# Second attention of a five-layer token mixer: position products of both batches in one pass, a third of the squares on VectorE

### What is the reference?

```python
q = silu(x @ Wq + bq); k = silu(x @ Wk + bk); v = silu(x @ Wv + bv); u = x @ Wu + bu
idx = S - 1 + jnp.arange(S)[None, :] - jnp.arange(S)[:, None]
rel = pos_w[idx]
pos_attn = jnp.einsum('nm,bmd->bnd', rel, v)                  # position products
...
scores = jnp.einsum('bhnd,bhmd->bhnm', qh, kh) / jnp.sqrt(jnp.float32(hd))
scores = jnp.where(causal[None, None], scores * scores, 0.0)   # squares
self_attn = jnp.einsum('bhnm,bhmd->bhnd', jax.nn.silu(scores), vh)
a = jnp.concatenate([self_attn, pos_attn], axis=-1)            # then layer norm, u * a @ Wf, relu, + x
```

### What does the change do?

The position products of both batches are made in one pass: `v2p` now holds SiLU of v of batch 0 and batch 1 side by side (64 + 64 columns), so that 16 products into `pp[2]` take the place of 32. They are issued between the first four projections. ACT copies the sum to `pos2` in two halves, and in the first pair of each batch two products with a 0/1 matrix `perm` place a batch's 64 rows in its accumulator and start it. In units with `u % 3 == 2` the square is made by DVE: a copy from PSUM to `g2`, then a product of that copy with the PSUM tile; the factor 1/16 goes into the SiLU's scale. DVE issues unit `u`'s square ahead of unit `u-2`'s mask.

```diff
+    into = 2 * D2 * (np.arange(C) // D2) + D2 + np.arange(C) % D2
+    put("perm", np.concatenate([(p[:, None] // C == b) & (into[p % C][:, None] == p[None, :]) for b in range(B)], axis=1))
...
-        v2p = l2("v2p", [P, NB * B, HEADS, 2 * D2])
+        v2p = l2("v2p", [P, NB * B, C])
+        pos2 = l2("pos2", [P, N])
...
+        def squared2(eng, u):
+
+            if u % 3 == 2:
+                eng.wait_ge(S("l2_sqd"), u // 3 + 1)
+            else:
+                eng.wait_ge(S("l2_sq"), u - u // 3 + 1)
...
-            nc.gpsimd.memset(v2p[:, :, :, :], 0.0).then_inc(S("l2_zero"), 1)
...
-                    pe.wait_ge(S("l2_sq"), u - 1)
+                    squared2(pe, u - 2)
...
-            def l2_positions(b, a, m):
+            def l2_positions(a, m):
 
                 o = N - P - m * P + a
-                mm(acc2[b][:, a:a + HALF], v2p[:, m * B + b, :, :].rearrange("p h d -> p (h d)"), relp[:, o:o + HALF], start=(m == 0), stop=False,
-                   skip_group_check=True)
+                i = mm(pp[2][:, a:a + HALF], v2p[:, B * m:B * m + B, :].rearrange("p b c -> p (b c)"), relp[:, o:o + HALF], start=(m == 0), stop=(m == NB - 1))
+                if m == NB - 1:
+                    i.then_inc(S("l2_pos"), 1)
 
             for t in range(NT2):
                 l2_proj(t)
+                if t == 0:
+                    pe.wait_ge(S("l2_v"), 1)
+                    pe.wait_ge(S("ld_relp"), 16)
+                if t < NT2 - 2:
+                    for m in range(NB // 2):
+                        l2_positions(t // 2 * HALF, NB // 2 * (t % 2) + m)
             for w in range(B * NP2 + 1):
                 if w < B * NP2:
                     b, k = divmod(w, NP2)
                     l2_scores(2 * w)
+                    if w == 0:
+                        pe.wait_ge(S("l2_pev"), 2)
                     l2_scores(2 * w + 1)
                     if k == 0:
 
                         pe.wait_ge(S("l2_silu"), NT2 * (b + 1))
-                        if b == 0:
-                            pe.wait_ge(S("l2_v"), 2)
-                            pe.wait_ge(S("ld_relp"), 16)
-                    for a, m in POS2[len(POS2) * k // NP2:len(POS2) * (k + 1) // NP2]:
-                        l2_positions(b, a, m)
+                        for a in range(0, N, HALF):
+                            mm(acc2[b][:, a:a + HALF], K("perm")[:, b * P:b * P + P], pos2[:, a:a + HALF], start=True, stop=False, skip_group_check=True)
                     if w in STEP2:
                         l2_proj(STEP2[w])
                 if w:
+                    if w == 1:
+                        pe.wait_ge(S("l2_v"), 2)
                     l2_pv(2 * w - 2)
                     l2_pv(2 * w - 1)
...
-            act.wait_ge(S("l2_zero"), 2)
-            for j, t in enumerate((v2h, v2p)):
-                A_(t[:, :, :, D2 * j:D2 * j + D2], v2b.rearrange("p n (h d) -> p n h d", d=D2), ACT.Silu).then_inc(S("l2_v"), 1)
+            act.wait_ge(S("l2_zero"), 1)
+            A_(v2p[:, :, :], v2b, ACT.Silu).then_inc(S("l2_v"), 1)
+            A_(v2h[:, :, :, 0:D2], v2b.rearrange("p n (h d) -> p n h d", d=D2), ACT.Silu).then_inc(S("l2_v"), 1)
 
             def l2_silu(t):
                 b, n, h = TASKS2[t]
 
             for t in range(NT2):
                 l2_silu(t)
+                if t >= NT2 - 2:
+                    a = (t - NT2 + 2) * HALF
+                    act.wait_ge(S("l2_pos"), t - NT2 + 3)
+                    A_(pos2[:, a:a + HALF], pp[2][:, a:a + HALF], ACT.Copy).then_inc(S("l2_pev"), 1)
...
-                    act.wait_ge(S("l2_s"), u + 1)
-                    if u >= 4:
-                        act.wait_ge(S("l2_pv"), u - 3)
-                    A_(g2[:, u % 4, :, 0:z - a], pp[1 + u % 2][:, :].rearrange("p (j n) -> p j n", j=2)[:, :, 0:z - a], ACT.Square,
-                       scale=float(D2) ** -0.5).then_inc(S("l2_sq"), 1)
+                    if u % 3 < 2:
+                        act.wait_ge(S("l2_s"), u + 1)
+                        if u >= 4:
+                            act.wait_ge(S("l2_pv"), u - 3)
+                        A_(g2[:, u % 4, :, 0:z - a], pp[1 + u % 2][:, :].rearrange("p (j n) -> p j n", j=2)[:, :, 0:z - a], ACT.Square,
+                           scale=float(D2) ** -0.5).then_inc(S("l2_sq"), 1)
                     if u % 2 == 0 and u // 2 - 1 in STEP2:
                         l2_silu(STEP2[u // 2 - 1])
                 if u >= 1:
                     w = u - 1
                     b, hp, m, a, z = U2[w]
-                    act.wait_ge(S("l2_sq"), w + 1)
-                    A_(g2[:, w % 4, :, 0:z - a], g2[:, w % 4, :, 0:z - a], ACT.Silu).then_inc(S("l2_gate"), 1)
+                    squared2(act, w)
+                    A_(g2[:, w % 4, :, 0:z - a], g2[:, w % 4, :, 0:z - a], ACT.Silu, scale=1.0 / D2 if w % 3 == 2 else 1.0).then_inc(S("l2_gate"), 1)
...
-            for u in range(len(U2)):
-                if diagonal2(u):
-
-                    dve.wait_ge(S("l2_gate"), u + 1)
-                    nv.tensor_tensor(g2[:, u % 4, :, 0:P], g2[:, u % 4, :, 0:P], bc(K("causal"), 1, 2), ALU.mult).then_inc(S("l2_mask"), 1)
+
+            def l2_square(u):
+
+                b, hp, m, a, z = U2[u]
+                dve.wait_ge(S("l2_s"), u + 1)
+                if u >= 4:
+                    dve.wait_ge(S("l2_pv"), u - 3)
+                t = pp[1 + u % 2][:, :].rearrange("p (j n) -> p j n", j=2)[:, :, 0:z - a]
+                g = g2[:, u % 4, :, 0:z - a]
+                link(nv.tensor_copy(g, t))
+                nv.tensor_tensor(g, g, t, ALU.mult).then_inc(S("l2_sqd"), 1)
+            for u in range(len(U2) + 2):
+                if u < len(U2) and u % 3 == 2:
+                    l2_square(u)
+                if u > 1 and diagonal2(u - 2):
+                    w = u - 2
+                    dve.wait_ge(S("l2_gate"), w + 1)
+                    nv.tensor_tensor(g2[:, w % 4, :, 0:P], g2[:, w % 4, :, 0:P], bc(K("causal"), 1, 2), ALU.mult).then_inc(S("l2_mask"), 1)
```

More of the change, by code:

```diff
@@ L112 @@
 for _n, _w in (("ident", P), ("pair", P), ("krow", 1), ("bones", P), ("pair64", P), ("ones2", 2), ("causal", P), ("id2", P),
-               ("ones128", P), ("cmask", NB // 2 * FRACS), ("qlo", 1), ("id4", P), ("hmask", HEADS), ("sel", NB * P)):
+               ("ones128", P), ("cmask", NB // 2 * FRACS), ("qlo", 1), ("id4", P), ("hmask", HEADS), ("perm", B * P), ("sel", NB * P)):
     CST[_n] = (_at, _at + _w)
@@ L457, in build @@
         STEP2 = dict(zip((0, 2, 4, 6, 8, 9), range(NT2, 2 * NT2)))
-        POS2 = [(a, m) for m in range(NB) for a in range(0, N, HALF)]
         Q3 = [(b, a, k, hp) for b in range(B) for a in range(2) for k in range(NB) for hp in range(HEADS // 2)]
```

### What did one profiled run look like?

One profiled execution on the slowest core, in us unless ns is written; L12 is line 12 of the kernel. 1 busy time (PEld: TensorE's weight loads), 2 busy tenths in 40 slices (PEclk: granted clock), 3 DMA queues, 4 the chain that ended last, 5 costly groups with the idle time before them and its releaser, 6 DMA issues.

```text
span 801.4 us, 9718 instructions
## 1 busy us (share of the span) xinstructions
PE 650.2 (81%) x4026; PEld 430.0 (54%) x4026; DVE 333.7 (42%) x595; ACT 338.5 (42%) x520; POOL 24.8 (3%) x27
## 2 busy tenths in 40 slices
PE   0489999388767789998599999999685999994584
PEld 0356556244336343336399999999562443331452
DVE  5763574593244333123453333342356244114402
ACT  2145445211024687873333333331254776650172
POOL 4400000100010000000000000000000000000000
PEclk9979999589877999996789999999887999996587
DMA  7300000375040000000001211110000000000000
GB/s 270 118 1 2 1 1 2 144 247 194 0 154 1 0 1 1 0 1 1 0 1 53 54 53 54 58 49 1 1 1 0 1 1 1 1 1 3 1 0 26
DMA packets 9840, 30.02 MB, mean 37 GB/s; under 512 B 1728, under 2 KB 2496, under 8 KB 9536
## 3 DMA queue, kind: packets, MB, share of 16 engines
q1 hardware_dynamic: 8784, 28.04, 10.2%
q10 hardware_dynamic: 1008, 1.30, 0.5%
HBM read 28.82 MB, written 0.52 MB: 37 GB/s over the span
## 4 chain that ended last, share of the span: by engine, by line
PE 72%; DVE 17%; ACT 6%; issue 4%; DVEq 0%; ACTq 0%
PE pp L895 8%; PE pp L888 7%; PE pp L974 7%; PE pp L717 4%; PE pp L956 4%; PE pp L629 3%; PE pp L607 3%; PE pp L787 2%; PE pp L664 2%; PE pp L859 2%; PE pp L725 2%; PE pp L860 2%; DVE q L1690 2%; PE pp L743 2%; PE pp L794 2%
## 5 line engine op out<-in xcount | busy, mean ns | idle before, releaser
L1281 ACT ACTIVATE p<-pp 128x1024 f32<-128x1024 f32 x64 | 62.0, 1021 | 38.9 <-PE pp L956 38.9
L1635 DVE TENSOR_TENSOR wbl<-pp,wbh 128x512 fp32r<-128x512 f32 x64 | 40.2, 685 | 83.2 <-ACT wbh L1240 83.0
L1240 ACT ACTIVATE wbh<-pp 128x512 fp32r<-128x512 f32 x64 | 33.6, 601 | 94.0 <-PE pp L860 94.0
L1195 ACT ACTIVATE g<-pp 128x1024 f32<-128x1024 f32 (+3 forms) x48 | 39.0, 812 | 17.3 <-PE pp L777 17.2
L956 PE MATMUL pp<-q,k 128*128 128x512 f32 x128 | 40.1, 437 | 6.9 <-DVE k L1690 6.7
L560 PE MATMUL pp<-xst,wl 128*128 128x512 f32 x68 | 34.7, 511 | 11.6 <-ACT act L1185 3.9
L895 PE MATMUL pp<-wbh,tzh 128*128 128x256 f32 (+1 forms) x192 | 43.2, 279 | 0.0
L895 PE MATMUL pp<-wbl,tzh 128*128 128x256 f32 (+1 forms) x192 | 43.2, 279 | 0.0
L895 PE MATMUL pp<-wbh,tzl 128*128 128x256 f32 (+1 forms) x192 | 42.4, 275 | 0.0
L956 PEld LDWEIGHTS pp<-q,k 128*128 128x128 f32 x128 | 22.4, 196 | 36.4 <-ACT p L1281 19.0
L1595 DVE TENSOR_TENSOR g<-g,cst 128x256 f32<-128x256 f32 x32 | 13.6, 426 | 66.6 <-ACT g L1203 66.5
(11 more groups left out here) (326 smaller groups left out, 1364.4 us busy)
## 6 DMA issues: line engine op xcount, KB each, us to landing
spec<-in_spec SPq DMA_DIRECT2D x16, 576.0 KB, 4.8
mraw<-in_mix SPq DMA_DIRECT2D x1, 4480.0 KB, 13.8
tz<-in_phi SPq DMA_DIRECT2D x16, 256.5 KB, 3.6
tz<-in_phi SPq DMA_DIRECT2D x16, 256.0 KB, 3.2
wraw<-in_proj SPq DMA_DIRECT2D x1, 1312.0 KB, 14.3
relp<-in_posw SPq DMA_DIRECT2D x1, 960.0 KB, 4.2
cst<-in_cst SPq DMA_DIRECT2D x1, 907.5 KB, 11.6
mask<-in_mask ACTq DMA_DIRECT2D x1, 736.0 KB, 10.1
```

The lines of the kernel that those rows point to most:

```text
L1281: A_(p3[p % 4][:, :], ring[p % 2][:, :], ACT.Exp).then_inc(S("l3_exp"), 1)
L1635: nv.tensor_tensor(wbl[kc % 2][:, n, :, :, :].rearrange("p n a k e -> p (n a k e)"), banks[q % 4], wbh[kc % 2][:, n, :, :, :].bitcast(F32) ...
```

### How long did it take before?

| what | value |
|---|---|
| median of three runs | 805.85 us |
| profiled execution: its own time, its span | 803.18 us, 801.4 us |
| mean granted TensorE clock | 0.897 |
| busy over the span: PE, DVE, ACT | 650.2, 333.7, 338.5 us |
| 286 to 294 us: PE, DVE, ACT busy, granted clock | 7.55, 2.68, 6.20 of 8 us, 1.00 |
| 342 to 350 us: PE, DVE, ACT busy, granted clock | 7.77, 0.85, 7.98 of 8 us, 1.00 |

### What was expected?

The prediction took the loop as a latency ring over three engines, with ACT close to full in its second half. 9 us lost ahead of it minus 6 gained in it made 3 us slower: 809 us, range 800 to 817.

### What happened to the run time?

Run time went up by 2.7%.

The changed kernel took 830.27 us in the median of four runs (820.87 to 835.41) against 805.66 us, a ratio of 1.0266 (95% interval 1.0178 to 1.0354): 24.6 us slower in the medians. The ratio goes by the three runs without the longest, which lies over 1.5% above the fastest and counts as a slow one. Timed a second time on another occasion it took 833.86 us (828.54 to 837.37) against 805.96, a ratio of 1.0332 (1.0265 to 1.0400). The profiled execution of the kernel before lies at the other end, with a span of 801.4 us.

The account below looks back on a forecast made before the run.

Parts of the forecast that it names:

- the first term: Ahead of the loop: position products delay later projections and the last key, so the loop starts about 9 us later.
- the second: In the loop of scores: 6 us gained in all by taking out position products and a third of ACT's squares.
- The start: Ahead of the loop: last key stacked near 272.3 instead of 263.5 us, the loop starting about 9 us later.
- The old waits: Ahead of the loop: TensorE's existing waits absorb only what remains of the 14 us of added position products.
- the gain in the loop: In the loop: about 6 us gained up to batch 1, about 1 lost after it, 1 gained at the start.
- the 15 us that the chain of waits puts on the position products: In the loop: the 32 position products leave it, about 15 us of its chain of waits.
- The price of a DVE square: In the loop: copy and multiply of a full square take about 2.45 us on DVE against 1.02 on ACT.
- its price of 1.88 us for two products: Ahead of the loop: 16 added position products on TensorE at 1.88 us for two, 14 us.
- The strongest way to the other side: Loop bound by ACT's and TensorE's work, DVE hiding the squares: 15 us or more gained, 799 us; faster given 0.25.

### Why was the prediction wrong?

The prediction was 809 us in a range of 800 to 817, the sum of 9 us lost ahead of the loop of scores and 6 us gained in it. Measured were 830.27 us, 24.6 us more than before. The direction was right, and it came from the first term; the second had the wrong sign.

- The main cause of the loss: 16 position products stand in TensorE's order ahead of the scores and cost 10.9 us there (16.3 to 27.2 us), while the loop of scores, squares, SiLUs, masks and value products that they were taken from gives nothing back and, with a third of the squares on DVE, grows by 11.4 us (93.2 to 104.6); and TensorE's granted clock falls with it, from 0.98 to 0.81 over the loop and from 0.72 to 0.57 in the norms behind it (the end of this attention, up to the first product of the next stage), which grow by 7.3 us (44.1 to 51.4) with unchanged instructions.
- The start was predicted at 9 us and came to 10.9 us, 27.2 to 27.5 us in each of the four kernels that made the pass. The mechanism was right: projections wait behind the products, and the last key is stacked late. The products were put at 14 us; eight times the 1.88 us for two is 15.0, and they took 16.1, because the first four ran mostly at 1.2 GHz and took 5.34 us, where groups at 2.4 GHz took 3.6. The old waits absorbed about 5 us, as forecast.
- The failed step is the gain in the loop, "about 6 us gained up to batch 1, about 1 us lost after it, and 1 us gained at the start", 6 us in all. Up to the copy of batch 0's accumulator (the batch 0 part) the loop lost 8.6 us (60.7 to 69.3) and behind it (the batch 1 part) 2.8 (32.5 to 35.3). The step began from the 15 us that the chain of waits puts on the position products, as time that leaves the loop. It didn't leave: with 28 of the 32 left out and nothing else changed the kernel took 807.12 us against 805.96, a ratio of 1.0014 (0.9990 to 1.0038). In the batch 1 part of the loop they only filled time in which TensorE would have waited, 32.51 us without them against 32.50, both at full clock; the batch 0 part took 62.0 us against 60.7, at a clock of 0.84 against 0.97. With the pass ahead but all squares on ACT the loop took 94.0 us and the kernel 821.14.
- The price of a DVE square was right: 2.45 us predicted, 1.225 us for the copy and 1.221 for the multiply measured. That the mask waits behind it was seen, but its cost was set too low: with the squares alone moved the loop grew by 4.5 us to 97.7 and the kernel took 811.76 us. With the whole change but masks ahead of squares in DVE's program the loop took 97.8 us instead of 104.6. The copy of 128x1024 fp32 out of PSUM took 1.225 us, the same as the product, where a cast of the same size out of SBUF took 0.69, so the copy was no cheap half of the pair. The Trainium skill's page "VectorE: DVE Perf Modes", section "Why PSUM operands drop a tier", gives an fp32 pass with a PSUM operand the base rate and no more; the trace agrees, 1.225 us beside 1.221.
- What the prediction left out altogether is the clock: its price of 1.88 us for two products is one at 2.4 GHz, and the norms behind the loop have no term in its sum. Alone, the position pass cost the loop 0.8 us and the squares 4.5; together they cost 11.4, about 6 us more than the sum, at a mean clock over the loop of 0.81 where the parts alone had 0.95 and 0.97. With products by a zero matrix added to the changed kernel's loop, 30.5 us busy of work for nothing, the clock there rose from 0.81 to 0.95, the loop fell from 104.6 to 99.9 us, the norms from 51.4 to 44.2, and the kernel took 824.06 us. The value products, the same instructions, fell from a mean of 618 to 494 ns. Idle time alone doesn't say where the clock falls: TensorE stood idle for 26.6 of the changed loop's 104.6 us at 0.81, and for 23.1 of 94.0 us at 0.95 with all squares on ACT. The Trainium skill's page "TensorE: Matmul & The Clock Gate", section "What's actually happening", says that the throttled state is the default and activity releases it; the kernel filled with products by zero agrees, 0.81 to 0.95.
- The strongest way to the other side, a loop bound by ACT's and TensorE's work, is refuted: TensorE's busy time in the loop fell by 7 us even at the slower clock and ACT's by 9.5, and the loop grew.

Left open: how much of the loop's 11.4 us is due to the longer chain of engines waiting for one another and how much to the slower clock, since no run changed one of them alone in the changed kernel (with the products by zero, at a clock of 0.95, 6.7 of the 11.4 us remained); how much of the 4.5 us for the squares alone is the masks' place behind them and how much the pair's 2.45 us against 1.02 on ACT, since masks first were run only together with the position pass; what besides idle time brings the clock down; and what the batch 0 part would take without position products at full clock. Open, too, are 2.5 us of the 32.1 between the profiled spans, in stages with equal instructions: the 4.8 us lost ahead of the second attention stand in both profiles of the changed kernel, were 5.1 us in the run that only left products out of the loop, and 0.3 us in the run that only moved the squares. Every stretch is read from one profiled execution of a kernel, two of the changed one, and executions of one kernel differ by 4 to 17 us, so the stretches show where time went and not a median.

### What carries over to other kernels?

A chain of waits names the work that ended last at each step; before counting that work as saved, ask what the engine would wait for in its place: a run with the work simply left out answers it (here the kernel without 24 us of its products was no faster). Work moved off a full engine into a ring, where each engine waits for the next, must be priced by what waits behind it in the new engine's program order, not by the busy time that leaves the old one. And products that look like a burden can keep TensorE's clock up, in the stage itself and in the one behind it: 30 products by zero took the loop from 104.6 to 99.9 us and the norms from 51.4 to 44.2.

### What did the runs show of the hardware?

- Products by a weight matrix of zeros hold the granted clock up: 0.93 and 1.00 in the two parts of the changed kernel's loop with them, 0.76 and 0.91 without. With the 32 real position products in the loop and the same squares on DVE it was 0.97 and 0.95.
- The clock of a stage can depend on the stage ahead: the norms ran at 0.71 to 0.72 and took 44.1 to 44.2 us behind a loop with its position products or zero products (three kernels), and at 0.57 to 0.62 and 48.2 to 51.4 us behind a loop without (four kernels), with the same instructions in all. Products added to the changed loop and nothing else took them from 51.4 to 44.2 us; products left out of the loop before and nothing else, from 44.1 to 48.4. It is not only the clock on entry: with the pass ahead and all squares on ACT the norms' first group of products took 3.70 us at 2.4 GHz, as in the kernel before, and the norms still took 48.4 us.
- The changed kernel's runs spread more (820.87 to 837.37 us over its eight, with a mean granted clock from 0.882 down to 0.855) than the kernel before's (802.95 to 809.26).
